# A decoder layer reordered: units by group of two batches, cross-attention and weight work spread over them

## The diff under test

The order of steps is rewritten; the arithmetic of each item stays. Units go group by group: for each of four head groups, both batches of the group (`unit`). T is kept in a ring of three stages, made three steps ahead, in place of two buffers of a whole group. Only part of the folding runs ahead of unit 0 (`BEFORE`); the rest stands in a table by step (`SETUP`), and the expert weights are fetched in twelve pieces of a ring of four and turned at steps 9 to 20. KP and QP hold two groups in place of all batches; keys go out and in by group, queries too, and scores of cross-attention begin at step 15. Experts begin at step 34 in place of 40. Four PSUM banks are shared in one fixed order by all that passes through PSUM once (`bank_order`): a filling waits until the filling four places ahead of it has been read. The experts' output has one bank in place of two by turns.

```diff
-XLEAD = 2 * UB
-XS = NU - XLEAD
-ST_LAG = XLEAD
-W0 = NU - UB
-F0 = NU + UB * 2
+F0 = NU + 2
...
+KT_STEP = lambda g: 5 + g
+W_STEP = lambda w: 9 + w
+Y_STEP = lambda g: UG * g + UG - 1 + PV_LAG
+Q_STEP = lambda g: Y_STEP(g) + 1
+SX_STEP = lambda x: UG * (x // UG) + Y_STEP(0) + 5 + (x % UG) // 2
+MX_STEP = lambda b: SX_STEP(UB * b + UB - 1) + 1
+ST_STEP = lambda m: Y_STEP(0) + 9 + m
+PX_STEP = lambda m: ST_STEP(m) + 2
+PXS_STEP = lambda b: PX_STEP(UB * b + UB - 1)
+X2_STEP = lambda b: PXS_STEP(b) + 3
+RT_STEP = lambda g: X2_STEP(GB * g + 1) + 2
...
+def unit(n):
+
+    grp, rest = divmod(n, UG)
+    u, half = divmod(rest, GB)
+    return grp, u, half
...
+def t_products(n):
+
+    return [t for t in ((2, 3) if n == 0 else (n + 3,)) if t < NT]
...
+SETUP = {
+    -1: [],
+    0: [("m", 2), ("wv", 0)],
+    1: [("wk", 3), ("wq", 3), ("o", 0)],
+    2: [("m", 3), ("xt", 1)],
+    3: [("o", 1)],
+    4: [("wv", 1)],
+    5: [("o", 2)],
+    6: [("o", 3)],
+    8: [("xt", 2)],
+    14: [("xt", 3)],
+}
...
+BEFORE = [("wk", 0), ("wq", 0), ("xt", 0), ("m", 0), ("wk", 1), ("wq", 1), ("t", 0), ("t", 1), ("m", 1), ("wk", 2),
+          ("wq", 2)]
...
+def bank_order():
+
+    out = list(BEFORE)
+    for n in range(STEPS):
+        out += [("mx", b) for b in range(B) if MX_STEP(b) == n]
+        out += [("rt", g) for g in range(NG) if RT_STEP(g) == n]
+        xs = scores(n)
+        out += [("sx", x) for x in xs[:1]]
+        out += [("t", t) for t in t_products(n)]
+        out += setup_items(n)
+        if 0 <= n - PT_LAG < NU:
+            out += [("v", n - PT_LAG), ("pt", n - PT_LAG)]
+        out += [("st", m) for m in range(NU) if ST_STEP(m) == n]
+        out += [("sx", x) for x in xs[1:]]
+        out += [("qt", g) for g in range(NG) if Q_STEP(g) == n]
+        out += [("x2t", b) for b in range(B) if X2_STEP(b) == n]
+    return out
...
-        QP = at("QP", 20, [P, H, NTOK], BF16)
-        KP = at("KP", 52, [P, H, NTOK], BF16)
+        QP = at("QP", 20, [P, 2, H, GP], BF16)
+        KP = at("KP", 36, [P, 2, H, GP], BF16)
...
+            def keys_in(g):
+
+                sp.wait_ge(k_out[g], 16 * PARTS)
+                if g >= 2:
+                    sp.wait_ge(s["st_full"], UG * (g - 1))
+                sp.dma_start(KP[0:KROWS, g % 2, :, :],
+                             k_rows[g].rearrange("i j (d h) k -> (i j d) h k", h=H)).then_inc(k_in[g], 16)
+                for half in range(GB):
+                    sp.dma_start(KP[KROWS + PARTS:KMAX, g % 2, :, half * P:(half + 1) * P],
+                                 mask_rows[GB * g + half, :, None, :].broadcast_to([PARTS, H, P])).then_inc(k_in[g], 16)
+
+            def queries(g):
+
+                sp.wait_ge(s["qt_done"], g + 1)
+                for j in range(PARTS):
+                    sp.dma_start(q_rows[g].rearrange("i j r q -> j r i q")[j], QT[:, :, :]).then_inc(q_out[g], 16)
+                sp.wait_ge(q_out[g], 16 * PARTS)
+                if g >= 2:
+                    sp.wait_ge(s["st_full"], UG * (g - 1))
+                sp.dma_start(QP[0:KROWS, g % 2, :, :],
+                             q_rows[g].rearrange("i j (d h) q -> (i j d) h q", h=H)).then_inc(q_in[g], 16)
...
+                for g in range(NG):
+                    if KT_STEP(g) + 1 == n:
+                        keys_out(g)
+                    if (KT_STEP(g) + 2 if g < 2 else UG * g + 12) == n:
+                        keys_in(g)
+                    if Q_STEP(g) + 1 == n:
+                        queries(g)
...
+            def room(kind, i):
+
+                at_ = filled[0]
+                assert order[at_] == (kind, i), (order[at_], kind, i)
+                filled[0] += 1
+                if at_ >= 4:
+                    pe.wait_ge(*emptied(*order[at_ - 4]))
+                return shared(kind, i)
```

More of the change, by code:

```diff
@@ new lines, in t_products, with setup_items @@
+def t_products(n):
[12 more added lines that the diff above has]
+}
+def setup_items(n):
+    out = list(SETUP.get(n, []))
+    out += [("kt", g) for g in range(NG) if KT_STEP(g) == n]
+    return out + [("w", i) for i in range(NW) if W_STEP(i) == n]
@@ new lines, in scores @@
+def scores(n):
+    return [x for x in range(NU) if SX_STEP(x) == n]
+BEFORE = [("wk", 0), ("wq", 0), ("xt", 0), ("m", 0), ("wk", 1), ("wq", 1), ("t", 0), ("t", 1), ("m", 1), ("wk", 2),
[16 more added lines that the diff above has]
+    return out
@@ L251, in decoder_layer @@
+        G_BANK, U_BANK, Y_BANK = 2, 3, 6
+        SHARED = (0, 1, 4, 7)
+        order = bank_order()
+        place = {item: i for i, item in enumerate(order)}
+        assert len(place) == len(order)
+        shared = lambda kind, i: bank[SHARED[place[kind, i] % 4]]
         dram = lambda name, shape, dt: nc.dram_tensor(name, shape, dt, kind="Internal").ap()
-        k_rows = dram("k_rows", [PARTS, PARTS, XH * H, NTOK], BF16)
-        q_rows = dram("q_rows", [B, PARTS, PARTS, XH * H, P], BF16)
@@ L274, in decoder_layer @@
-        m_out = [sem(f"m_out{b}") for b in range(B)]
-        m_in = [sem(f"m_in{b}") for b in range(B)]
[L276 to L287, removed]
@@ L289, in decoder_layer @@
-        k_step = lambda b: 2 * b + 3
-        q_step = lambda b: UB * b + TAIL + 2
-        by_dve = lambda m: m < EL_DVE and m % 2 == 1
+        wq_in = [sem(f"wq_in{i}") for i in range(2)]
+        raw_in = [sem(f"raw_in{i}") for i in range(RAW)]
+        q_out = [sem(f"q_out{g}") for g in range(NG)]
+        q_in = [sem(f"q_in{g}") for g in range(NG)]
+        k_out = [sem(f"k_out{g}") for g in range(NG)]
+        k_in = [sem(f"k_in{g}") for g in range(NG)]
+        m_in = [sem(f"m_in{b}") for b in range(B)]
@@ new lines, in _ @@
+                for w in range(RAW, NW):
+                    if W_STEP(w - RAW) + 1 == n:
+                        sp.wait_ge(s["w_full"], w - RAW + 1)
+                        weights_in(w)
+                for grp in range(NG):
+                    if F0 + E * (grp + 1) + 3 == n:
+                        for b in range(GB * grp, GB * grp + GB):
+                            sp.wait_ge(s["out_ready"], b + 1)
+                            sp.dma_start(out[b], OUT[:, b, :]).then_inc(s["stored"], 16)
@@ new lines, in _ @@
+                k = n - PT_LAG
+                if 0 <= k < NU:
+                    act.wait_ge(s["v_full"], k + 1)
+                    if k >= 3:
+                        act.wait_ge(s["pv_full"], k - 2)
+                    a.activation(VP[:, k % 3, :], shared("v", k)[:, :], ACT.Copy).then_inc(s["v_done"], 1)
+                for m in range(NU):
+                    if ST_STEP(m) == n:
+                        act.wait_ge(s["st_full"], m + 1)
+                        if m >= 4:
+                            act.wait_ge(s["px_full"], m - 3)
+                        if m >= 2:
+                            act.wait_ge(*el_done(m - 2))
+                        if m == 0:
+                            act.wait_ge(k_out[NG - 1], 16 * PARTS)
+                        a.activation(EH[:, m % 4, :], shared("st", m)[:, :], ACT.Exp).then_inc(s["eh_done"], 1)
+                        a.activation(E32[:, m % 2, :], shared("st", m)[:, :], ACT.Exp).then_inc(s["e32_done"], 1)
@@ L608, in _ @@
+                for b in range(B):
+                    if PXS_STEP(b) == n:
                         act.wait_ge(s["px_full"], UB * b + UB)
@@ L674, in _, with token_stats @@
-            dve.wait_ge(s["gb_in"], 32)
-            for i in range(2):
-                c = slice(512 * i, 512 * i + 512)
-                dve.wait_ge(s["setup_full"], X0 + i + 1)
-                v.tensor_scalar(XTF[:, c], sbank(X0 + i)[:, :], GBC[:, 0:1], GBC[:, 1:2], ALU.mult,
+            def token_stats(i, bs):
+                dve.wait_ge(x_in_sem[i], 16)
+                for b in bs:
+                    ins = v.bn_stats(BST[:, b, :], X[:, b, :])
+                link(ins)
+                for b in bs:
+                    ins = v.bn_aggr(BMV[:, b, :], BST[:, b, :])
+                link(ins)
+                c = slice(bs[0], bs[-1] + 1)
+                v.tensor_scalar(VE[:, c], BMV[:, c, 1], EPS, None, ALU.add).then_inc(s["stats_x"], 1)
@@ new lines, in token_norm, with tokens_full @@
+            def token_norm(grp):
+                dve.wait_ge(s["rstd_x"], min(grp, 1) + 1)
+                for b in range(GB * grp, GB * grp + GB):
+                    v.tensor_scalar(XHAT[:, b, :], X[:, b, :], BMV[:, b, 0:1], RS[:, b:b + 1], ALU.subtract,
+                                    ALU.mult).then_inc(s["xhat_done"], 1)
+            def tokens_full(grp):
+                c = slice(grp * GP, (grp + 1) * GP)
+                if grp == 0:
+                    dve.wait_ge(s["gb_in"], 32)
+                dve.wait_ge(s["xt_full"], grp + 1)
+                v.tensor_scalar(XTF[:, c], shared("xt", grp)[:, 0:GP], GBC[:, 0:1], GBC[:, 1:2], ALU.mult,
@@ L727, in route @@
+            token_stats(0, range(0, GB))
+            token_norm(0)
+            queries_turned(0)
+            tokens_full(0)
+            tokens_low(0)
```

(198 more changed lines are left out.)

1145 lines of the change are left out of this document (452 added, 693 removed).

## The program it belongs to

```python
x = _layernorm(x + _L0_attn_ref(x, ...))        # layer norm, 16 heads of 64, softmax, output projection
x = _layernorm(x + _L0_xattn_ref(ctx, x, ...))  # 16 heads of 8, key bias, length mask, softmax
x = _layernorm(x + _L0_ffn_ref(x, ...))         # 8 experts, top 2 of the router, silu(gate) * up, down
...
# self-attention, per head
scores = jnp.einsum('bhqd,bhkd->bhqk', q * scale, k * scale)
out = jnp.einsum('bhqk,bhkd->bhqd', jax.nn.softmax(scores), v)
...
# cross-attention: the context is the query's memory, keys and values are its halves
logits = jnp.einsum('bhqd,bhkd->bhqk', Q, Kh) + b + MASK_VALUE * (1.0 - valid)
...
# experts
g = jax.nn.silu(flat @ gate_w[e].T)
u = flat @ up_w[e].T
out = out + w_e[:, None] * (g * u @ down_w[e].T)
```

## Baseline

| what | before |
|---|---|
| median of 3 runs | 301.46 us (301.19 to 301.83) |
| span of the profiled execution | 301.1 us |
| TensorE matmul busy | 257.7 us (86%) |
| VectorE busy | 209.9 us (70%) |
| ScalarE busy | 181.3 us (60%) |
| GpSimd busy | 144.6 us (48%) |

### One profiled run, no edit

How to read it: one execution, slowest core, us unless ns; L and a number is a source line. 1 busy time by engine, 2 the same in 40 slices (tenths; PEclk the granted TensorE clock), 3 DMA queues, 4 the chain that set the end, 5 groups by cost and what they waited for, 6 DMA issues and landing times.

```text
span 301.1 us, 6349 instructions
## 1 busy us (share of the span) xinstructions
PE 257.7 (86%) x2088; PEld 235.4 (78%) x2088; DVE 209.9 (70%) x528; ACT 181.3 (60%) x555; POOL 144.6 (48%) x227
## 2 busy tenths in 40 slices
PE   2598899999999991299988588997799999999991
PEld 1487689999998990188867477896799998999991
DVE  2767866877777772059787486478869788879752
ACT  2466787777777773037667377763786854554451
POOL 3431143434344331037876457665897874432322
PEclk9999999999999998579999755559999999999998
DMA  7361001142525682338511611000000000000000
GB/s 242 86 161 23 9 0 41 39 103 64 124 57 116 151 174 25 61 78 225 134 42 42 183 41 43 2 4 0 5 4 2 2 17 2 0 21 0 19 2 17
DMA packets 40715, 17.78 MB, mean 59 GB/s; under 512 B 32922, under 2 KB 39076, under 8 KB 40612
## 3 DMA queue, kind: packets, MB, share of 16 engines
q1 hardware_dynamic: 39068, 16.86, 23.3%
q10 hardware_dynamic: 1616, 0.53, 0.9%
HBM read 11.74 MB, written 5.25 MB: 56 GB/s over the span
## 4 chain that ended last, share of the span: by engine, by line
PE 54%; DVE 12%; SPq 8%; ACT 8%; DMA 7%; issue 6%; POOL 3%; POOLq 0%; DVEq 0%; ACTq 0%
PE bank L926 11%; PE bank L927 9%; PE bank L928 9%; PE bank L1212 7%; SPq L343 6%; PE bank L1151 6%; ACT EX L563 4%; PE bank L1141 3%; PE bank L951 3%; DMA KP<-ONES 2%; PE bank L1004 2%; DMA X<-in_x 2%; PE bank L1018 1%; DVE NMX L824 1%; DMA q_rows<-QT 1%
## 5 line engine op out<-in xcount | busy, mean ns | idle before, releaser
L428 POOL TENSOR_TENSOR EX<-EX,RCP 128x512 f32<-128x512 f32 x32 | 33.2, 1038 | 67.0 <-DVE RCP L870 67.0
L563 ACT ACTIVATE EX<-bank,NMX 128x128 f32<-128x128 f32 x128 | 45.2, 370 | 10.0 <-DVE NMX L824 9.6
L594 ACT ACTIVATE WY<-bank,WT 128x128 f32<-128x128 f32 x64 | 20.0, 364 | 30.5 <-PE bank L1212 26.5
L774 DVE TENSOR_REDUCE NMX<-bank 128x4 f32<-128x512 f32 x32 | 21.9, 683 | 22.1 <-PE bank L1004 22.1
L1151 PE MATMUL bank<-VP,PTs 128*128 128x128 f32 x256 | 34.8, 280 | 0.0
L1212 PE MATMUL bank<-WD,HT 128*128 128x128 f32 x256 | 34.1, 276 | 0.5 <-DVE HT L894 0.5
L473 POOL TENSOR_TENSOR EL<-E,EH 128x512 f16<-128x512 f32 x24 | 28.4, 1184 | 10.3 <-ACT E L625 7.7
L517 ACT ACTIVATE Th<-bank 128x512 fp32r<-128x512 f32 x32 | 19.2, 599 | 22.0 <-PE bank L928 21.4
L1151 PEld LDWEIGHTS bank<-VP,PTs 128*128 128x128 f32 x256 | 32.0, 196 | 0.0
L1212 PEld LDWEIGHTS bank<-WD,HT 128*128 128x128 f32 x256 | 31.3, 191 | 0.7 <-DVE HT L894 0.7
L459 POOL TENSOR_TENSOR Z<-WY,Z 128x256 f32<-128x256 f32 x28 | 20.8, 741 | 21.0 <-ACT WY L594 19.9
(11 more groups left out here) (174 smaller groups left out, 795.3 us busy)
## 6 DMA issues: line engine op xcount, KB each, us to landing
k_rows<-KT SPq DMA_DIRECT2D x24, 96.0 KB, 2.0
q_rows<-QT SPq DMA_DIRECT2D x24, 96.0 KB, 1.9
QP<-q_rows SPq DMA_DIRECT2D x8, 288.0 KB
KP<-k_rows SPq DMA_DIRECT2D x1, 2304.0 KB
DRAW<-in_L_ffn_down_w SPq DMA_DIRECT2D x1, 1024.0 KB, 5.5
WK<-in_L_attn_Wk ACTq DMA_DIRECT2D x2, 256.0 KB, 4.5
X<-in_x SPq DMA_DIRECT2D x1, 512.0 KB, 5.2
WQ<-in_L_attn_Wq SPq DMA_DIRECT2D x1, 512.0 KB, 6.8
```

Of the source, the lines that this page charges most:

```text
L428: g.tensor_tensor(e, e, RCP[:, n % 4, :, None].broadcast_to([P, HU, P]), ALU.mult).then_inc(s["p_norm"], 1)
L563: ins = a.activation(EX[:, n % 3, j * P:(j + 1) * P], bank[S_BANK[n % 2]][:, j * P:(j + 1) * P], ACT.Exp, bias=NMX[:, n % 4, j:j + 1], acc ...
L774: v.tensor_reduce(NMX2[:, b % 2, HU * u:HU * u + HU], sx_bank(x)[:, :].rearrange("q (h k) -> q h k", h=HU), axis=AX_X, op=ALU.max, negate= ...
```

## On the chip

The edit cost 2.3% of the run time.

| what | before | after |
|---|---|---|
| median | 301.32 us (300.70 to 301.83, 4 runs) | 307.95 us (306.52 to 310.39, 4 runs) |
| span of the profiled execution | 301.1 us | 304.7 us |
| TensorE matmul busy | 257.7 us | 253.6 us |
| VectorE busy | 209.9 us | 208.1 us |

The ratio of the runs is 1.0227, with a 95% interval of 1.017 to 1.0284: 2.3% slower. The whole interval lies above 1, so the kernel is slower; that it is slower by a full 2% is not certain. The profiled execution, at 306.52 us, is the fastest of the four.

A forecast was written before the change was run, and what follows sets the result against it. The prediction took TensorE, busy 257.7 of 301.1 us, to set the time. It summed 301.5 - 12.2 (keys) - 5 (cross-attention) - 14 (clock) - 2 (start) + 3 (new waits) = 271 us, range 258 to 288 us.

The forecast's parts named there:

- The wait for the keys: TensorE's idle time while all key operands are fetched at once; fetching by group from step 5 on takes 12.2 us off.
- The clock: TensorE in four windows below full clock, an estimated 17.6 us lost; most goes with the idle stretches, 14 us off.
- Idle time beside the cross-attention: From 165 to 210 us, 7.9 us idle on TensorE; cross-attention spread over units and experts takes 5 us off.
- The start: Folding spread over the units, but its matmuls stay and loads still come first; 2 us gained.
- New waits: Charge of 3 us for shared PSUM banks, one expert output bank and queries needed about four steps after normalisation.
- the other candidates named: Sources of the 3 us charge: four shared PSUM banks in strict order, one expert output bank, queries needed soon after normalisation.
- strongest way to slower: TensorE waits inside units for queries through DRAM: four uncovered waits cost 36 us, clock gain lost, 321 us; slower overall 0.07.

## Looking back

### Why the prediction was wrong

Forecast were 271 us, 258 to 288 us; measured were 307.95 us.

In the profiled executions the span grew by 3.6 us: TensorE's busy time fell by 4.1 us (257.7 to 253.6) and its idle time rose by 7.7 us. The forecast's sum had taken 14 us off for the clock, which would have to show in the busy time, and 12.2 + 5 + 2 - 3 = 16.2 us off the idle time. So most of the miss, about 24 us, is idle time.

**Main cause of the slowdown.** The change gave the split keys, which go out to DRAM and come back in another layout, one buffer of a group in place of two of a batch, and let a group come every step where a batch had come every second step. In the changed kernel ScalarE stood 1.31, 4.38 and 1.82 us until the group before had left, and VectorE and TensorE stood behind it (TensorE up to 4.25 us). With two buffers of a group, and nothing else, the kernel took 300.82 us in place of 307.95 us, level with the kernel before. So the single buffer, at this pace, makes up the whole slowdown; keys at the old pace in a single buffer were not tried. The prediction did not see it; it read the keys as harmless because they go out early, "long ahead of use". They do; what was late was the buffer, not the data. The 7.1 us are a fifth of the 37 us between forecast and result: the rest is gains that did not come.

**The wait for the keys, 12.2 us off: right.** TensorE no longer stands 12.2 us for the fetch of all key operands; its longest wait for a DMA is now 2.2 us.

**The clock, 14 us off: right in kind, too large.** Before, four windows of 15 us came to an estimated 17.6 us of lost time; two more below full clock, at 0.93 and 0.96, add 0.6 and 0.4 us, 18.6 us in all. After, the six full windows of 15 us below it come to 1.4 + 1.2 + 1.1 + 2.1 + 1.1 + 1.2 = 8.1 us by the same sum. That is about 10.5 us gained, not 14, since new stops bring new drops. It stays an estimate: TensorE's busy time, in which slower matmuls show, fell by only 4.1 us, and what made up the difference was not separated.

**Idle time beside the cross-attention, 5 us off: wrong.** In the windows that begin with the experts TensorE's idle time rose from 106.0 - 94.4 = 11.6 us to 122.7 - 99.8 = 22.9 us. The experts begin 12.8 us earlier, by their first tanh, and take 112.6 us in place of 96.5 us.

**The start, 2 us gained: not borne out as such.** The first unit's exponential begins at 22.2 us in place of 34.0 us, but the folding that was put off has to be paid in the steps after it, with 3.3 us of waits for its low halves.

**New waits, 3 us: the step that failed.** From 15 us on TensorE's idle time rose from 34.6 to 42.6 us although the 12.2 us went; about 20 us came in place of the 3. The charge left out the key buffer, and the other candidates named were only partly those at work. The four shared banks never showed up as a wait of any size. The single output bank cost 3.9 us of waits, but passing the output through the shared banks (with two key buffers and two transposes a step later, 297.50 us) brought longer waits for VectorE in their place. The queries' way through DRAM, which the forecast had priced at 36 us as its strongest way to slower, stopped TensorE for 3.1 us in all.

Beside the keys the largest new waits are for chains that end in the step in which TensorE needs them: 8.9 us for the normalised queries and 5.2 us for the second residual. Moving these two transposes a step later lowered the two waits by 7 us in the trace, but waits for other VectorE and ScalarE results grew by 6 us, and the time was 306.05 us, not clearly less. With the key buffers doubled and one group's expert weights used for all, leaving out most of the routing of three groups (9 us of VectorE work) took the time from 299.93 to 292.75 us. So around the borders between expert groups VectorE's routing is on the path. Giving an estimated 5.5 us of other VectorE work back to GpSimd gained nothing (302.06 us against 300.82 us), though there a cost on GpSimd may hide a gain. TensorE had the highest total in the profile before, and the prediction took that for the limit everywhere; the total says nothing of a border where VectorE is busy 10.9 of 12.4 us (with two key buffers).

**What stays open.** With two key buffers and the experts begun two steps later, spreading the routing over four steps gave 2.1 us (299.34 to 297.25 us). How the rest of the new idle time splits between later chains, cross-attention that was only moved into the experts' stage, and folding inside the units was not isolated.

### What to carry to other kernels

When work is spread over a pipeline, ask of every buffer that a DMA empties who waits for it to be free, and what stands behind that wait in the same engine's program: a single buffer is enough only while the next filling comes later than the DMA ends, and here the wait stood on three engines. Idle time of the busiest engine comes back only if the engines that feed it have room at that place; count each engine's work per step, at the fullest step, before taking idle time off. And a wait that names an engine is only the last link: follow the chain back before moving the waiting instruction.

### What the runs showed of the hardware

A VectorE normalisation (128 x 128, SBUF to SBUF) took a median of 344 ns, but 1851 ns once, just while GpSimd ran two instructions, and 0.74 us once beside a single one. The long one, VectorE first, then GpSimd, in the changed kernel (start us, us, instruction):

```profile
227.45 1.85 DVE L928 TENSOR_SCALAR X<-Y,TMV,TRS 128x128 f32<-128x128 f32 x1 [0.79 <-POOL TRS L484]
```

```profile
227.39 0.71 POOL L538 TENSOR_TENSOR Z<-WY,Z 128x256 f32<-128x256 f32 x1
228.07 1.14 POOL L551 TENSOR_TENSOR EL<-E,EH 128x512 f16<-128x512 f32 x1
```

GpSimd's pair ends at 229.21 us, VectorE's instruction at 229.30 us; TensorE's 3.4 us stop before the second residual's transpose ends right behind it, at 229.44 us. The Trainium skill, "SBUF — State Buffer", section "Who interferes with whom", says that VectorE instructions of this kind can take a port pair that they share with GpSimd, and that the one that issues first holds it for its whole instruction; the times fit that.

The granted clock fell behind short stops. TensorE stood from 77.83 to 81.52 us; then (changed kernel, windows around it):

```profile
78.00:81.00 3.00, 0.00 (x0) 0.00 (x0) 1.54 (x5) 1.98 (x8) 1.89 (x4) 1.00 0.00 0
82.00:85.00 3.00, 3.00 (x15) 2.81 (x14) 1.46 (x3) 1.42 (x5) 2.21 (x4) 0.59 0.00 0
86.00:90.00 4.00, 4.00 (x32) 3.69 (x31) 2.61 (x5) 2.07 (x8) 2.26 (x4) 1.00 0.63 163
```

The 0.59 is a mean over time at 2.4 GHz (1.00) and at 1.2 GHz (0.5). The drop comes after the stop, when the matmuls run again: of the same two products (L1025 and L1026, XTl with Mh and XTh with Ml), one behind the other, the second starts 0.22 us after the first at 82.62 us and 0.12 us after it at 88.03 us. So here a stop of 3.7 us costs more than its length.
